# Key and value projection by three tiles of 128 tokens, values moved by DMA, keys second in the step

## What was changed

Keys and values are projected in three tiles of 128 tokens that start at tokens 0, 128 and 240, the last two overlapping by 16, in place of four groups of 92: 36 matmuls a step instead of 48. The values are split in `v_rows`, in the order of the tiles, and six DMA transfers bring them into `v`, in the order of the groups. The keys take slot 1 (`K = 1`), ahead of the query tiles 1 and 2, in slots 2 and 3. The cast and the subtraction of the values come right behind slot 1's. The orders on PE, ACT and DVE follow.

```diff
-        K = 3
-        TILE_AT = [0, 1, 2, None]
+        K = 1
+        TILE_AT = [0, None, 1, 2]
+        KV_AT = [0, P, WT - P]
+        KV_COLS = [P, WT - 2 * P, P]
...
+            def move_values(at):
+                sp.wait_ge(v_lo_done, count(at) + 1)
+                if not first_step(at):
+                    sp.wait_ge(pv_done, 4 * count(at))
+                for g, row, j, from_row, n in value_pieces():
+                    sp.dma_start(v[row:row + n, :, g, :].bitcast(F32), v_rows[from_row:from_row + n, :, j, :].bitcast(F32))\
+                        .then_inc(v_moved, 16)
...
                 # ScalarE
                 if front:
                     turned_high(1)
+                    values_high()
                 if rear:
                     out_high(2)
                 if front:
                     square(2)
-                    square(K)
+                    square(3)
                 if rear:
                     out_high(3)
                 if front:
                     turned_high(2)
-                    values_high()
-                    turned_high(K)
+                    turned_high(3)
...
-                def keys_values(g, chunks=range(KC)):
+                def keys_values(j, chunks=range(KC)):
...
-                        hi, lo = (hn[:, i, k, c, g * GT:g * GT + GT] for k in range(2))
+                        hi, lo = (hn[:, i, k, c, at:at + P] for k in range(2))
                         w, wl = weights(front, c, slice(QW, QW + 2 * HD))
-                        mm = products(kv_ps[0:GT, g, :], ((hi, w), (lo, w), (hi, wl)), c == 0, c == KC - 1)
+                        mm = products(kv_ps[:, j, :], ((hi, w), (lo, w), (hi, wl)), c == 0, c == KC - 1)
...
                 # TensorE; output(j) is unchanged and waits for
                 # pe.wait_ge(normalised, 4 * f + TILE_AT.index(1 + j) + 1)  (j < 2)
                 def attended(g):
                     if g == 0:
-                        pe.wait_ge(v_lo_done, r + 1)
+                        pe.wait_ge(v_moved, 16 * len(value_pieces()) * (r + 1))
...
                 if front:
                     keys_values(0)
-                    query(1, range(0, 2))
+                    keys_values(1)
                 if rear:
                     denominators(1)
                     attended(0)
                     scores(3)
                 if front:
-                    keys_values(1)
-                    query(1, range(2, KC))
+                    keys_values(2)
+                    query(1, range(0, 2))
                 if rear:
                     denominators(2)
                     attended(1)
                 if front:
                     turn(0)
-                    keys_values(2)
-                    query(2, range(0, 2))
+                    query(1, range(2, KC))
+                    query(2, range(0, 1))
                 if rear:
                     denominators(3)
                     attended(2)
                 if front:
                     turn(1)
-                    query(2, range(2, KC))
-                    keys_values(3)
+                    query(2, range(1, KC))
                 if rear:
                     attended(3)
                     output(0)
...
                 if front:
-                    turn(K)
+                    turn(3)
...
                 # VectorE
                 if front:
                     turned_low(1)
+                    values_low()
                     sums(2)
                 if rear:
                     divide(3)
                 if front:
-                    sums(K)
+                    sums(3)
                     normalise(2)
                 if rear:
                     out_low(3)
                 if front:
-                    normalise(K)
+                    normalise(3)
                 if rear:
                     add(0)
                 if front:
                     turned_low(2)
-                    values_low()
                 if rear:
                     add(1)
                 if front:
-                    turned_low(K)
+                    turned_low(3)
```

More of the change, by code:

```diff
@@ L459, in attend @@
         v = sb("v", [GT, 2, GPW, HD], F32R)
+        v_rows = sb("v_rows", [P, 2, TPW, HD], F32R)
         e = sb("e", [GT, 2, REP * GT])
@@ L492, in attend @@
         v_lo_done = sem("v_lo_done")
+        v_moved = sem("v_moved")
         scores_done = sem("scores_done")
@@ L515, in attend, with rows_at, parts_at, value_pieces @@
         FIRST_PARTS = [(c, half) for half in range(2) for c in range(KC)]
-        K = 3
-        TILE_AT = [0, 1, 2, None]
+        K = 1
+        TILE_AT = [0, None, 1, 2]
+        KV_AT = [0, P, WT - P]
+        KV_COLS = [P, WT - 2 * P, P]
+        def rows_at(s):
+            return P if s == K else ROWS[TILE_AT[s]]
+        def parts_at(s):
+            return TPW if s == K else REP
+        def value_pieces():
+            out = []
+            for g in range(GPW):
+                at, end = g * GT, g * GT + GT
+                while at < end:
+                    j = max(j for j in range(TPW) if KV_AT[j] <= at)
+                    n = min(end, KV_AT[j] + P) - at
+                    out.append((g, at - g * GT, j, at - KV_AT[j], n))
+                    at += n
+            return out
         def count(at):
@@ L583, in step @@
                     u, i = front
+                if rear:
+                    move_values(rear)
+                if front:
                     sp.wait_ge(w_lo_done, 2 * KC + count(front))
@@ L604, in step @@
                     for s in range(4):
-                        R = GT if s == K else ROWS[TILE_AT[s]]
+                        R, n = rows_at(s), parts_at(s)
                         pool.wait_ge(var_ready, 4 * count(front) + s + 1)
-                        pool.tensor_tensor(rs[0:R, s, :], var[0:R, s, :], minus_half[0:R, :], ALU.pow)\
+                        pool.tensor_tensor(rs[0:R, s, 0:n], var[0:R, s, 0:n], minus_half[0:R, 0:n], ALU.pow)\
                             .then_inc(rs_ready, 1)
@@ L678, in square @@
                     if s == K:
-                        act.activation(squares[0:GT, :].rearrange("p (g d) -> p g d", g=GPW), kv_ps[0:GT, :, 0:HD],
-                                       ACT.Square).then_inc(squared, 1)
+                        act.activation(squares[:, 0:TPW * HD].rearrange("p (j d) -> p j d", j=TPW),
+                                       kv_ps[:, 0:TPW, 0:HD], ACT.Square).then_inc(squared, 1)
                     else:
@@ L687, in values_high @@
                     if rear:
-                        act.wait_ge(pv_done, 4 * r + 4)
+                        act.wait_ge(v_moved, 16 * len(value_pieces()) * f)
                     act.wait_ge(normalised, 4 * f + K + 1)
-                    act.copy(v[:, 0], kv_ps[0:GT, :, HD:2 * HD]).then_inc(v_hi_done, 1)
+                    act.copy(v_rows[:, 0], kv_ps[:, 0:TPW, HD:2 * HD]).then_inc(v_hi_done, 1)
                 def guess_reciprocals(g):
@@ L792, in query @@
                         pe.wait_ge(h_added, TPW * (r - 1) + 2 + j)
-                    if j == 2:
+                    if j == 2 and 0 in chunks:
                         pe.wait_ge(normalised, 4 * f + 1)
@@ L803, in query @@
                         mm.then_inc(raw_done, 1)
-                def keys_values(g, chunks=range(KC)):
-                    i = front[1]
-                    if g == 0 and 0 in chunks and rear:
+                def keys_values(j, chunks=range(KC)):
+                    i, at = front[1], KV_AT[j]
+                    if j == 0 and 0 in chunks and rear:
                         pe.wait_ge(v_lo_done, f)
                         pe.wait_ge(normalised, 4 * (f - 1) + K + 1)
-                    if g == 0 and first_step(front):
+                    if j == 0 and first_step(front):
                         pe.wait_ge(w_lo_done, 2 * KC)
                     for c in chunks:
-                        hi, lo = (hn[:, i, k, c, g * GT:g * GT + GT] for k in range(2))
+                        hi, lo = (hn[:, i, k, c, at:at + P] for k in range(2))
                         w, wl = weights(front, c, slice(QW, QW + 2 * HD))
-                        mm = products(kv_ps[0:GT, g, :], ((hi, w), (lo, w), (hi, wl)), c == 0, c == KC - 1)
-                    if g == GPW - 1:
+                        mm = products(kv_ps[:, j, :], ((hi, w), (lo, w), (hi, wl)), c == 0, c == KC - 1)
+                    if j == TPW - 1 and KC - 1 in chunks:
                         mm.then_inc(raw_done, 1)
                 def turn(s):
-                    R = GT if s == K else ROWS[TILE_AT[s]]
                     pe.wait_ge(normalised, 4 * f + s + 1)
@@ L826, in turn @@
                         pe.wait_ge(turned_lo, 4 * f + s - 1)
-                    for n in range(REP):
-                        mm = pe.transpose(turn_ps[:, s % 2, n * R:n * R + R], normed[0:R, s % 2, n * HD:n * HD + HD],
+                    for n in range(parts_at(s)):
```

(18 more changed lines are left out.)

## The computation

```python
def _L0_attn_ref(x_q, Wq, Wk, Wv, Wo):      # x_q (128, 23, 512)
    q = jnp.einsum('btc,chd->bthd', x_q, Wq)
    k = jnp.einsum('btc,chd->bthd', x_q, Wk)
    v = jnp.einsum('btc,chd->bthd', x_q, Wv)
    q = _qk_norm(q)                          # q / sqrt(mean(q*q) + 1e-6), by head
    k = _qk_norm(k)
    k = jnp.repeat(k, N_REP, axis=2)         # N_REP = 4
    v = jnp.repeat(v, N_REP, axis=2)
    logits = jnp.einsum('bqhd,bkhd->bhqk', q, k) * scale
    attn = jax.nn.softmax(logits, axis=-1)
    out = jnp.einsum('bhqk,bkhd->bqhd', attn, v)
    return out.reshape(B, Tq, -1) @ Wo
h = h + _L0_attn_ref(_layernorm(h, axis=-1), ...)
```

## Where the time went without the edit

| what | number |
|---|---|
| median of 3 runs | 1960.83 us |
| the profiled execution | 1960.09 us, span 1958.2 us |
| PE busy over the span | 1842.1 us (94%) |
| DVE, ACT, POOL busy | 1323.2 (68%), 1031.9 (53%), 583.4 us (30%) |
| 300 to 600 us (attention): PE, DVE, ACT busy | 298.84, 219.00, 169.36 us |
| granted PE clock there | 1.00 |
| matmuls of the key/value projection, L775 `kv_ps` | x1536 (48 a step), PE busy 204.2 us |
| weight loads of the same | x1536, 189.6 us |
| mean clock granted over the span | 0.971 |

### One profiled run, no edit

How to read it: one execution, slowest core, us unless ns; L and a number is a source line. 1 busy time by engine, 2 the same in 40 slices (tenths; PEclk the granted TensorE clock), 3 DMA queues, 4 the chain that set the end, 5 groups by cost and what they waited for, 6 DMA issues and landing times. The chain is left out here.

```text
span 1958.2 us, 35639 instructions
## 1 busy us (share of the span) xinstructions
PE 1842.1 (94%) x10925; PEld 1616.9 (83%) x10925; DVE 1323.2 (68%) x2679; ACT 1031.9 (53%) x2238; POOL 583.4 (30%) x910
## 2 busy tenths in 40 slices
PE   5999699999999999999999984999949999999997
PEld 4788588888888888888888874988949999999996
DVE  4999577776777776776776763545247777777773
ACT  3444455555555555555565552432136666666663
POOL 2555311111111111111111103211734445444442
PEclk9999799999999999999999986999979999999999
DMA  4345512112112112122122107572768888888884
GB/s 123 125 144 161 160 39 76 53 60 75 42 71 75 46 66 75 37 75 75 37 75 75 37 7 194 171 210 93 140 193 225 230 233 232 232 232 233 232 232 75
DMA packets 145517, 243.17 MB, mean 124 GB/s; under 512 B 43072, under 2 KB 96512, under 8 KB 140352
## 3 DMA queue, kind: packets, MB, share of 16 engines
q1 hardware_dynamic: 125840, 197.86, 32.6%
q0 software_dynamic: 19632, 44.75, 10.7%
HBM read 189.49 MB, written 53.06 MB: 124 GB/s over the span
## 5 line engine op out<-in xcount | busy, mean ns | idle before, releaser
L607 POOL TENSOR_TENSOR rs<-var,aminus_half 128x4 f32<-128x4 f32 (+2 forms) x128 | 154.8, 1209 | 774.5 <-DVE var L937 774.5
L775 PE MATMUL proj_ps<-aw,hn 128*128 (+3 forms) x1146 | 295.8, 398 | 6.2 <-DVE aw L1061 3.5
L775 PE MATMUL proj_ps<-aw,o_t 128*128 (+3 forms) x1152 | 290.5, 401 | 0.0
L775 PEld LDWEIGHTS proj_ps<-aw,o_t 128*128 128x128 f32 (+1 forms) x1152 | 208.0, 185 | 48.2
L1912 PE MATMUL egu_ps<-ext_hi,ew_hi 128*128 128x256 f32 x840 | 240.2, 286 | 6.7 <-DVE ext_lo L1977 5.8
L775 PEld LDWEIGHTS proj_ps<-aw,hn 128*128 128x128 f32 (+1 forms) x1146 | 202.1, 184 | 47.3 <-issue 4.5
L1912 PE MATMUL egu_ps<-ext_lo,ew_hi 128*128 128x256 f32 x840 | 237.7, 283 | 0.0
L1912 PE MATMUL egu_ps<-ext_hi,ew_lo 128*128 128x256 f32 x840 | 237.5, 283 | 0.0
L775 PE MATMUL kv_ps<-aw,hn 128*92 (+1 forms) x1536 | 204.2, 282 | 0.4 <-DVE aw L625 0.4
L775 PEld LDWEIGHTS kv_ps<-aw,hn 128*92 128x92 f32 x1536 | 189.6, 158 | 6.9 <-DVE aw L625 1.1
L1962 DVE TENSOR_TENSOR ew_lo<-eraw,ew_hi 128x896 fp32r<-128x896 f32 x120 | 131.1, 1092 | 80.8 <-ACT ew_hi L1855 80.8
(11 more groups left out here) (228 smaller groups left out, 4200.6 us busy)
## 6 DMA issues: line engine op xcount, KB each, us to landing
hn<-normed_t SPq DMA_DIRECT2D x32, 1472.0 KB, 7.1
eraw<-in_L_ffn_w SPq DMA_DIRECT2D x120, 224.0 KB, 3.0
eraw<-in_L_ffn_w SPq DMA_DIRECT2D x120, 192.0 KB, 3.8
eraw<-in_L_ffn_w SPq DMA_DIRECT2D x90, 256.0 KB, 4.7
sxt<-normed_t SPq DMA_DIRECT2D x8, 1472.0 KB, 8.1
normed_t<-ht POOLq DMA_DIRECT2D x16, 512.0 KB, 4.1
normed_t<-fht SPq DMA_DIRECT2D x16, 512.0 KB, 4.8
xin<-in_x SPq DMA_DIRECT2D x16, 460.0 KB
```

The source lines that it names most:

```text
L607: pool.tensor_tensor(rs[0:R, s, :], var[0:R, s, :], minus_half[0:R, :], ALU.pow)\
L775: mm = pe.matmul(out, lhs, rhs, start=start and n == 0, stop=stop and n == len(pairs) - 1)
```

## Forecast, written ahead of the run

TensorE, busy nearly without a gap, was taken as the bound; gaps less the freed block add 1.9 to 2.7 us a step, 59 to 84 us in 31 steps, a possible 50 us for the clock aside: 2040 us, range 1990 to 2105.

## Measured

Change in run time: +6.4%.

The changed kernel takes 2082.66 us (median of 4 runs, 2080.7 to 2086.12) against 1959.24 us before in the same comparison: a ratio of 1.0636, with a 95% interval of 1.0619 to 1.0652, that is 123.4 us more. The profiled execution has a span of 2078.8 us, 120.6 us more than before, and its mean granted TensorE clock is 0.936 against 0.971.

What follows compares the result with a forecast made beforehand.

Steps and rivals of the forecast that it cites:

- The keys and values in three tiles free 1.41 us a step, 45 us: Attention on TensorE: a 128-token block costs the same as one of 92, so one block less frees 45 us in 32 steps.
- The first output tile waits for slot 2: TensorE, first output tile: waits for query tile 1's normalisation on VectorE, now slot 2, a gap of 3.3 to 4.1 us.
- The clock: TensorE behind each gap: if the clock fell every time, 1.7 us a step, 50 us more, would come on top.
- The moved values cost nothing: Value transfers in the attention: they have most of a step to land, so they cost nothing.
- The strongest way to the other side: VectorE early enough that TensorE hardly waits, the freed block stays: about 1920 us; chance of faster 0.1.

## Looking back

### Why the prediction was right, and where its sum was short

The main cause of the slowdown is a wait on TensorE. In every step of the attention the output projection goes in three tiles, and the first of them (the first output tile) writes the PSUM bank that query tile 1 was projected into. So it must wait until VectorE has normalised query tile 1. VectorE normalises four things in a step, one per slot. The change put the keys into slot 1 and so moved query tile 1 from slot 1 to slot 2, behind the last softmax division and the sums of slot 3. TensorE, which had no gap there, now stands 3.3 to 3.6 us in each of 31 steps, 106.3 us, and the clock that falls in these gaps costs 57 us more. With only that wait put into the kernel before, its gaps 2.2 to 2.5 us long, the kernel became 114.2 us slower; the changed kernel with the keys put back into the last slot took 1936.03 us, 146.6 us less.

- **The keys and values in three tiles free 1.41 us a step, 45 us.** Right: a block of 12 matmuls with 128 tokens takes 1.41 us like one with 92, with the same 256 columns streamed through. The Trainium skill, page "TensorE: Matmul & The Clock Gate", section "Wait — 56ns, not 53.3ns?", lets the distance of two matmuls follow the streamed columns at 2.4 GHz plus a small constant. The trace agrees in kind, with 1.41 us / 12 = 118 ns for 256 columns at either width of the weights. In size it differs: an estimate from the page's rule gives 109 ns, and the measured 118 decides. With the three tiles and the transfers but the keys last, half of the 45 us stayed, 22.5 us.
- **The first output tile waits for slot 2.** Right, in place and size: 3.3 to 4.1 us were estimated, 3.31 to 3.55 measured. From the start of the last division to the end of the normalisation are 2.07 us (625.82 to 627.89 in one step), against 2.05 taken from the trace before. The division itself started 1.13 us behind the end of the last attended group, because the values' subtraction and slot 2's sums lay ahead of it.
- **The clock.** This is the term that the forecast left out. The waits less the freed matmuls were put at 59 to 84 us, which gives 2020 to 2045 us, and the 2040 us forecast lie in there; the fall of the clock was told only as 50 us that might come on top. It came: the gap took the clock to 0.50, and in 27 of 31 steps the tile behind it needed 4.2 to 5.3 us instead of 2.80. With the gap filled by matmuls whose result nobody reads, the kernel took 2026.04 us, 56.6 us less, at a clock of 1.00. So the waits alone come out inside the predicted 2020 to 2045 us, and with the 50 us the sum would have been 2070 to 2095 us, around the measured 2082.66. The Trainium skill, the same page, section "HAM oscillation — how this bites in real kernels", describes a wait in every tile behind which each burst of matmuls starts at the reduced clock. The trace agrees for 27 of the 31 steps, with a clock of 0.50 from 627 to 633 us in one of them; in the other 4 the tile ran at full clock.
- **The moved values cost nothing.** Right as far as it is shown: TensorE never waited for them. The slow tile ran beside their transfers, but once the gap was filled it ran beside the same transfers at full speed.
- **The strongest way to the other side** was put at about 1920 us, if VectorE were early enough that TensorE hardly waits. It was not early enough. Even with slot 2's squares, sums and normalisation pulled ahead the kernel took 1977.14 us: the wait of 3.5 us became 0.8, but the second output tile then waited 0.9 us for slot 3. From start to start the two waits cost 2.06 us a step, more than the 1.41 us freed.

### What to carry to other kernels

When the order of work changes, follow each buffer and not only the data: here the keys' place did not matter to any product, but it moved the release of a bank by one slot behind a full VectorE. On an engine that runs without gaps, price a new periodic wait as its length plus what the matmuls behind it may lose to the clock. Here gaps of 3.4 us cost on average 1.9 us more a step in slower matmuls, gaps of 2.3 us 1.1 us, and gaps of 0.5 to 1.2 us nothing. Look in the trace of before for a gap of that size to see whether the clock falls. Judge the parts of a change apart: the three tiles with their transfers were worth 22.5 us, and the reordering that came with them cost 146.6.

### What was not expected of the hardware

With only the wait put into the kernel before, TensorE's clock fell to 0.50 behind gaps of only 2.23 to 2.45 us, ahead of which the engine had been busy without a pause for over 25 us. It did so in most steps but not in all, with gaps of nearly equal length: there 22 of 31 first output tiles were slowed. In the changed kernel 4 of 31 ran at full clock, after gaps of 3.31 to 3.34 us, and the others partly or wholly at 1.2 GHz. With slot 2 pulled ahead, two waits of 0.5 to 1.2 us in a step left the clock at 1.00. What decides in which steps the clock falls is not shown.
